# Decoder layer on one core: a new order of the first loads, two runs of unread matmuls, and the cross keys projected after the relative scores

## What was changed

- The input `xT` is the first load of SyncE. The first two weights go by ScalarE's queue, the shift pattern comes third, and the cross-attention's four loads are issued after the last image transfer of the keys. The second queries' and keys' images are written ahead of the stacking of keys 1.
- GpSimd first clears 256 columns of `g_whole`, and TensorE multiplies them three times before the input is waited for. Five more matmuls of 512 columns follow when the first keys' images are written. Nobody reads the products.
- The second half of `q_st` is cleared by ScalarE after it has issued the stacking of keys 0, not by VectorE at the start.
- The cross keys are projected after the last relative group, and have a place of their own in `PAIRS`; only one relative group (before: two) precedes the first unit of maxima.
- GpSimd waits for all four cuts before it adds the far values. The copy of the gate weights moves from behind relative group 14 to behind group 17.

```diff
-REL_FIRST = 2
-PAIRS = ([("rel", n) for n in range(2 * REL_GROUPS)] + [("xv", 0)] + [("unit", q) for q in range(UNITS)] +
+REL_FIRST = 1
+PAIRS = ([("rel", n) for n in range(2 * REL_GROUPS)] + [("kT", 0), ("xv", 0)] + [("unit", q) for q in range(UNITS)] +
...
-            sp.dma_start(cpat[:], shift_rows).then_inc(ld_pattern, 16)
-            sp.dma_start(w_sb[:, 0:2], w_self[:, 0:2]).then_inc(ld_x[0], 16)
             for f in range(2):
                 sp.dma_start(xT_sb[:, :, f * P:(f + 1) * P], xT[:, :, f * P:(f + 1) * P]).then_inc(ld_x[f], 16)
+            sp.dma_start(cpat[:], shift_rows).then_inc(ld_pattern, 16)
...
-            for dst, src in ((ctx_sb[:], ctxT), (xw_sb[:], w_cross), (cols[:], columns),
-                             (rows[:], vectors.partition_broadcast(P))):
-                sp.dma_start(dst, src).then_inc(ld_cross, 16)
...
             stack_queries(0)
-            stack_keys(sp, 1)
             write_queries(1)
             write_keys(1)
+            stack_keys(sp, 1)
             stack_keys(sp, 2)
             stack_queries(1)
             stack_keys(sp, 3)
+            for dst, src in ((ctx_sb[:], ctxT), (xw_sb[:], w_cross), (cols[:], columns),
+                             (rows[:], vectors.partition_broadcast(P))):
+                sp.dma_start(dst, src).then_inc(ld_cross, 16)
...
+            pe.wait_ge(warm_set, 1)
+            for _ in range(3):
+                mm(ps[:, 6, 0:256], g_whole[:, 0:P], g_whole[:, 0:256], start=True, stop=True)
             pe.wait_ge(ld_x[0], 16 * 2)
...
-            pe.wait_ge(ld_cross, 16 * N_CROSS)
-            for n in range(2):
-                mm(ps[:, KT_BANK[n], :], xw_sb[:, WK, :], ctx_sb[:, n * 512:(n + 1) * 512],
-                   start=True, stop=True).then_inc(kT_ready, 1)
...
+            pe.wait_ge(k_out[0], 16)
+            for _ in range(5):
+                mm(ps[:, 6, :], w_sb[:, WO, :], w_sb[:], start=True, stop=True)
+
+            def cross_keys():
+                pair_free("kT", 0)
+                pe.wait_ge(ld_cross, 16 * N_CROSS)
+                for n in range(2):
+                    mm(ps[:, bank_of("kT", 0) + n, :], xw_sb[:, WK, :], ctx_sb[:, n * 512:(n + 1) * 512],
+                       start=True, stop=True).then_inc(kT_ready, 1)
...
-            pe.wait_ge(kT_copied, 2)
...
                 elif REL_FIRST + u == 2 * REL_GROUPS:
+                    cross_keys()
+                elif REL_FIRST + u == 2 * REL_GROUPS + 1:
                     cross_projection()
...
+            act.dma_start(w_sb[:, 0:2], w_self[:, 0:2]).then_inc(ld_x[0], 16)
             upper(0, q_part[:, 0, IMAGE.index(0), :])
...
-            act.wait_ge(ld_cross, 16 * N_CROSS)
-            for n in range(2):
-                act.wait_ge(kT_ready, n + 1)
-                run(kT[:, n * 512:(n + 1) * 512], ps[:, KT_BANK[n], :], ACT.Identity,
-                    bias=cols[:, COL_XBK:COL_XBK + 1]).then_inc(kT_copied, 1)
             stack_keys(act, 0)
+            run(q_st[:, 1].rearrange("p h e k b -> p (h e k b)").bitcast(F32),
+                vw[:, V_RUN:V_RUN + 1].to_broadcast([P, H * P * B // 2]), ACT.Copy).then_inc(zeros_set, 1)
...
-                if n == 14:
+                if n == 17:
                     copy_gate_weights()
+            copy_cross_keys()
+            copy_shift(AHEAD // G - 2)
             copy_cross_values()
-            copy_shift(AHEAD // G - 2)
...
+            gp.memset(g_whole[:, 0:256], 0.0).then_inc(warm_set, 1)
             gp.memset(vw_at[:, :, :, :, DK:VC], 1.0)
...
             pool.wait_ge(ld_relv, 16 * 2)
+            pool.wait_ge(parts_done, len(CUTS))
...
-            for f in range(2):
-                v.memset(q_st[:, f].rearrange("p h e k b -> p (h e k b)").bitcast(F32), 0.0).then_inc(zeros_set, 1)
+            v.memset(q_st[:, 0].rearrange("p h e k b -> p (h e k b)").bitcast(F32), 0.0).then_inc(zeros_set, 1)
```

More of the change, by code:

```diff
@@ L238, in build @@
         q32_copied, far_ready, far_masked = sem("q32_copied"), sem("far_ready"), sem("far_masked")
-        pattern_set = sem("pattern_set")
+        pattern_set, warm_set = sem("pattern_set"), sem("warm_set")
         zeros_set = sem("zeros_set")
@@ L282, in build @@
         CUT_BANK = (0, 1, 2, 7)
-        KT_BANK = (3, 6)
         N_STACK = SLOTS
@@ L454, in pair_free @@
                     pe.wait_ge(rel_copied, m + 1)
+                elif kind == "kT":
+                    pe.wait_ge(kT_copied, 2)
                 elif kind == "xv":
@@ L817, in _, with copy_cross_keys @@
                     ACT.Copy).then_inc(v_copied, 1)
-            act.wait_ge(ld_cross, 16 * N_CROSS)
-            for n in range(2):
-                act.wait_ge(kT_ready, n + 1)
-                run(kT[:, n * 512:(n + 1) * 512], ps[:, KT_BANK[n], :], ACT.Identity,
-                    bias=cols[:, COL_XBK:COL_XBK + 1]).then_inc(kT_copied, 1)
-            stack_keys(act, 0)
+            stack_keys(act, 0)
+            run(q_st[:, 1].rearrange("p h e k b -> p (h e k b)").bitcast(F32),
+                vw[:, V_RUN:V_RUN + 1].to_broadcast([P, H * P * B // 2]), ACT.Copy).then_inc(zeros_set, 1)
+            def copy_cross_keys():
+                act.wait_ge(ld_cross, 16 * N_CROSS)
+                for n in range(2):
+                    act.wait_ge(kT_ready, n + 1)
+                    run(kT[:, n * 512:(n + 1) * 512], ps[:, bank_of("kT", 0) + n, :], ACT.Identity,
+                        bias=cols[:, COL_XBK:COL_XBK + 1]).then_inc(kT_copied, 1)
             def copy_cross_values():
```

## The computation

```python
def _L0_attn_ref(x, Wq, Wk, Wv, Wo, b_o, rel_k_emb, rel_v_emb):
    Q = (x @ Wq.T).reshape(B, S, H, dk)      # K, V alike
    rel_idx = jnp.clip(pos[None, :] - pos[:, None], -MAX_REL, MAX_REL) + MAX_REL
    rel_k, rel_v = rel_k_emb[rel_idx], rel_v_emb[rel_idx]
    scores = jnp.einsum('bihd,bjhd->bhij', Q, K) * inv_sqrt_dk
    scores = scores + jnp.einsum('bihd,ijd->bhij', Q, rel_k) * inv_sqrt_dk
    attn = jax.nn.softmax(scores, axis=-1)
    ctx = jnp.einsum('bhij,bjhd->bihd', attn, V) + jnp.einsum('bhij,ijd->bihd', attn, rel_v)
    return ctx.reshape(B, S, D) @ Wo.T + b_o

x = _layernorm(x + _L0_attn_ref(...))
x = _layernorm(x + _L0_xattn_ref(x, ctx_1024, ctx_1024, mask, ...))   # k, v = projections of ctx_1024
x = _layernorm(x + _L0_ffn_ref(x, ...))                               # 128 -> 512 -> 512 -> 512 -> 128
```

## Baseline

| what | before |
|---|---|
| median of 3 runs (lowest to highest) | 255.8 us (254.56 to 256.0) |
| profiled execution: its own time / its span | 254.72 / 252.9 us |
| busy in the span: PE, DVE, ACT, POOL | 201.8, 165.1, 125.7, 89.3 us |
| first row maximum on VectorE starts at | 25.96 us |
| last row maximum ahead of the first score unit ends about | 68.0 us |
| chain that ended last: DVE, PE, ACT, issue, DMA | 40%, 39%, 10%, 4%, 3% |

### One profiled run, no edit

The page is one execution under the profiler, slowest core; times in us unless marked ns, Lnnn a source line. Parts: engine busy times, 40 slices in busy tenths (PEclk is TensorE's granted clock), DMA queues, the critical chain, the costliest instruction groups (busy, mean ns, idle before and its releaser), DMA issues.

```text
span 252.9 us, 4804 instructions
## 1 busy us (share of the span) xinstructions
PE 201.8 (80%) x1906; PEld 148.7 (59%) x1906; DVE 165.1 (65%) x353; ACT 125.7 (50%) x197; POOL 89.3 (35%) x149
## 2 busy tenths in 40 slices
PE   1962978777898788992969699666798999889990
PEld 0442755555465666672837576444576888568790
DVE  6994899998999956379674557768354052622505
ACT  2530665772055588554455971544479324564220
POOL 6540022360876474427784222341700020000303
PEclk9995799999579999997699979999799999999998
DMA  5799778401000000050400040200000000000101
GB/s 153 218 226 221 194 191 247 146 3 31 0 5 0 3 18 18 3 165 5 134 34 0 3 166 4 83 0 3 0 0 0 3 1 0 0 0 3 43 0 41
DMA packets 13774, 14.95 MB, mean 59 GB/s; under 512 B 1592, under 2 KB 10936, under 8 KB 13368
## 3 DMA queue, kind: packets, MB, share of 16 engines
q1 hardware_dynamic: 13560, 13.86, 18.9%
q10 hardware_dynamic: 192, 0.79, 1.5%
HBM read 12.34 MB, written 2.29 MB: 58 GB/s over the span
## 4 chain that ended last, share of the span: by engine, by line
DVE 40%; PE 39%; ACT 10%; issue 4%; DMA 3%; SPq 1%; POOL 1%; POOLq 0%; DVEq 0%; ACTq 0%
PE ps L686 13%; DVE mq L1227 13%; PE ps L575 4%; DVE R L1250 4%; DVE mr L1230 3%; DVE q_st L1181 3%; DVE catt L1277 3%; DMA q_st<-q_way 2%; PE ps L530 2%; DVE relt L1265 2%; PE ps L511 2%; PE ps L470 2%; PE ps L671 2%; DVE ps L1247 2%; PE ps L546 2%
## 5 line engine op out<-in xcount | busy, mean ns | idle before, releaser
L1227 DVE TENSOR_REDUCE mq<-ps 128x2 f32<-128x512 f32 x64 | 41.0, 683 | 6.1 <-PE ps L490 6.1
L686 PE MATMUL ps<-hid,h_upper 128*128 128x512 f32 x128 | 42.2, 411 | 3.3 <-DVE hid L1372 1.6
L1090 POOL TENSOR_SCALAR rstd<-mv 128x2 f32<-128x2 f32 x12 | 3.8, 314 | 78.5 <-DVE mv L1320 78.1
L686 PEld LDWEIGHTS ps<-hid,h_upper 128*128 128x128 f32 x128 | 23.7, 193 | 10.9 <-DVE hid L1372 3.0
L857 ACT ACTIVATE poth<-ps 128x512 f32<-128x512 f32 x32 | 19.0, 593 | 21.5 <-DVE ps L1247 18.2
L490 PE MATMUL ps<-k_st,q_st 128*128 128x256 bf16 x128 | 26.2, 310 | 3.2 <-DVE mq L1227 2.5
L686 PE MATMUL ps<-hid,h_lower 128*128 128x512 f32 x64 | 25.3, 395 | 0.0
L842 ACT ACTIVATE R<-ps 128x1024 f32<-128x1024 f32 x16 | 16.1, 1025 | 15.7 <-PE ps L470 15.7
L1250 DVE TENSOR_TENSOR R<-ps,R 128x512 f32<-128x512 f32 x32 | 21.9, 685 | 0.3
L511 PE MATMUL ps<-flat,k_st 128*128 128x128 bf16 x256 | 22.0, 234 | 0.0
L1075 POOL COPY flat<-q_st 128x512 bf16<-128x512 bf16 x32 | 21.3, 671 | 0.0
(11 more groups left out here) (146 smaller groups left out, 423.0 us busy)
## 6 DMA issues: line engine op xcount, KB each, us to landing
k_st<-k_way SPq DMA_DIRECT2D x18, 128.0 KB, 2.9
h_whole<-in_h SPq DMA_DIRECT2D x2, 1024.0 KB, 4.9
q_st<-q_way SPq DMA_DIRECT2D x12, 128.0 KB, 3.3
q_way<-q_part SPq DMA_DIRECT2D x4, 192.0 KB, 4.1
k_way<-k_part SPq DMA_DIRECT2D x4, 192.0 KB, 3.9
k_st<-k_way ACTq DMA_DIRECT2D x6, 128.0 KB, 4.9
slide<-in_relv SPq DMA_DIRECT2D x1, 768.0 KB, 5.4
xT_sb<-in_xT SPq DMA_DIRECT2D x2, 256.0 KB, 3.6
```

The source lines that it names most:

```text
L686: last = mm(ps[:, BANKS[f][o], :], h_part[layer][m][:, c:c + P], hid[f][:, layer, a, k, :], start=(k == 0 and n == 0), stop=(k == NO - 1 a ...
L1227: v.tensor_reduce(mq[:, at, h:h + 2], ps[:, n % 2, :].rearrange("p (h j) -> p h j", h=2), AX.X, ALU.max).then_inc(nat_read, 1)
```

## Forecast, written ahead of the run

The serial head up to the first row maximum was taken as the bound: 7.2 us saved (1.4, 1.5, 2.5, 1.8), less 0.5 and 1.7 added, net about 5, from 255.8 to 250.8 us, range 247.3 to 254.4.

## On the chip

The kernel now needs 1.7% more time.

The change makes the kernel slower: 259.31 us (258.38 to 261.21, 4 runs) against 255.28 us (254.56 to 256.0, 4 runs) in the same comparison, ratio 1.0167 with a 95% interval of 1.01 to 1.0235. That is 4.0 us more where 5 us less were forecast, and outside the predicted range.

A forecast was written before the change was run, and what follows sets the result against it.

The forecast's parts named there:

- VectorE's clearing of the second half holds the first cut; without it 1.4 us are won: Head: the first queries' upper part is ready at 7.96 us but VectorE clears until 9.39; removing that saves 1.4 us.
- The input first and a warm array give 1.5 us: Head, first queries: loading the input first and having TensorE's array warm saves perhaps 1.5 us more.
- Without the cross-attention's loads the last stacking transfer of the queries takes 3.5 to 4 us instead of 6.31; 2.5 us: Head, queries' last stacking transfer: with the cross loads gone from ahead of it, 6.31 us becomes 3.5 to 4, saving 2.5.
- One relative group at full clock saves 1.8 us: From the queries' arrival: two relative groups and first natural scores took 1.86 and 0.85 us; about 0.9 remains, 1.8 saved.
- ScalarE's clearing costs 0.5 us: Head: ScalarE's clearing of the second half starts near 17 us and delays its first copy, costing perhaps 0.5 us.
- The cross keys between the maxima cost 1.7 us: Among the row maxima: the cross keys, moved there, stall VectorE as the cross values do, adding 1.7 us.
- All that the head saves moves the rest forward: After the first row maximum at about 26 us VectorE is back to back with maxima, so head savings shift everything later.
- The other side: gate weights behind group 17 hold back the shifts, and the first scores wait; 257 us: Maxima and first scores wait for later stacking and GpSimd's late shifts, eating 6 to 7 us; 257 us; slower given 0.06.

## Review

### Why the prediction was wrong

The main cause of the slowdown is that instructions of VectorE stand still while GpSimd reads SBUF, in two places on the critical path: the reordering brought the first hold about and made the second longer. In the head, the load of the shift pattern went from first to third, so GpSimd's two pattern copies ran to 13.19 us and not to 9.87, and two operations of the first cut took 2.37 and 3.97 us where they take 0.43 and 0.69. With the pattern loaded first and copied by ScalarE ahead of the cuts and by GpSimd behind them, the first row maximum came 4.5 us earlier and the kernel took 255.8 us, level with the kernel before (ratio 0.9992, where the changed kernel has 1.0167). At the end of the maxima, GpSimd's bias addition (2.34 us) fell over VectorE's last addition of 16 elements, which then took 2.27 us; with only that GpSimd instruction moved later, the addition took 0.18 us and the kernel 256.5 us, ratio 1.0017. (In the kernel before, the same bias addition held an operation in this place for 0.54 us.) With both holds taken away (the pattern copied as just said, the copy of the gate weights back behind group 14) the kernel took 255.1 us, ratio 0.9942: 1.5 us under the kernel before and not 5, so the other steps of the sum fell short too.

The Trainium skill, page "SBUF — State Buffer", section "Who interferes with whom", states this: "A DVE instruction with two SBUF inputs contends with a GpSimd instruction that reads SBUF", that casts and copies can do so too in their two-port modes, and that whichever is issued first keeps the shared ports for its whole instruction. This case agrees: the subtract with two SBUF operands (3.97 us) and the cast (2.37 us) ended only 0.5 and 0.3 us behind the end of a copy, while the subtract from PSUM took its usual 0.69 us in the midst of one. The page also says that reductions never contend; the two maxima under GpSimd's moved bias addition (84.3 to 86.7 us) took 1.28 us as everywhere, but they read PSUM, so no run here tests it for a reduction that reads SBUF.

Step by step:

- *VectorE's clearing of the second half holds the first cut; without it 1.4 us are won.* Wrong, and the step that mattered most. In the kernel before, the clearing ended at 9.39 us and GpSimd's copies at 9.87. The clearing hid a second hold behind it: with it gone and the copies at their old place, the cut's parts were still ready only at 11.1 us, as before (11.12). That the pattern, and with it GpSimd's copies, moved to a later place had no term in the sum at all, and it took the parts to 13.73 us.
- *The input first and a warm array give 1.5 us.* Right in size, ScalarE's first upper part started 1.35 us earlier (6.01 for 7.36), and lost to the same hold: the parts of the first queries were ready at 13.73 us for 11.12.
- *Without the cross-attention's loads the last stacking transfer of the queries takes 3.5 to 4 us instead of 6.31; 2.5 us.* Wrong in its premise. Those loads had all landed at 12.5 us in the kernel before, and that transfer was issued at 17.19, so they were not in its way. In the changed kernel it took 5.7 us from its issue to its landing, and the queues carried 235 GB/s for 239. Now the stacking of the keys lands last; its last transfer took 5.86 us, and 5.54 us when the pattern was copied by ScalarE and the head was 4.5 us shorter. The stacking of the other operand and the writes of the second images ran beside these transfers; that these set their length is not shown.
- *One relative group at full clock saves 1.8 us.* From the queries' arrival to the first maximum it is 1.57 us for 2.32, so 0.75 saved: the keys arrived last. Without any of the unread products the first maximum was 0.45 us later and the kernel took 259.9 us, not distinguishable from 259.3.
- *ScalarE's clearing costs 0.5 us.* It ended at 25.08 us, before the first relative group, and cost nothing on the path.
- *The cross keys between the maxima cost 1.7 us.* The stretch with the cross projections became 1.05 us longer, so the term was too large. Cutting their products from 512 columns to 16 gave nothing (259.5 us), but the cross values behind them then ran at a granted clock of 0.55 to 0.59, and GpSimd's bias addition held VectorE until 72.46 us in any case; the price of the products alone stays open.
- *All that the head saves moves the rest forward.* The rule was right, with the sign reversed: 0.85 us from the head, 1.05 from the cross projections and 1.73 from the longer hold at the end make the first score 3.63 us later, of 4.0 us in the medians.
- *The other side: gate weights behind group 17 hold back the shifts, and the first scores wait; 257 us.* It named the trigger but not what it does. With that copy alone moved back the kernel took 258.0 us (for 259.3, intervals of the ratios overlap); but the late shifts held nothing by themselves, they pushed GpSimd's bias addition over VectorE's.

Behind the first score the profiled execution lost 2.9 us more, nearly all of it between 125 and 205 us, with a granted clock of 0.74 from 120 to 140 us for 0.89 before. It was the slowest of the four (261.2), and in the profiled executions of the other kernels, with the same late stages, this was 1.6 us or less in all but one, itself the slowest of its ten. It is no part of the cause named; why the clock differs there stays open.

### What to carry to other kernels

When an instruction moves on VectorE, or a load moves that starts GpSimd, lay the two engines' timelines side by side: VectorE's casts from SBUF, and its operations with two SBUF operands, can be held for a whole GpSimd instruction, as they were here, and long copies on GpSimd belong where VectorE reads PSUM. A wait that ends the idle time of an engine can hide a second one that ends a little later (here 9.39 and 9.87 us); before a saving is put in the sum, look for the next release behind it. In the chain of waits, an "issue" of some us behind a tiny operation is worth a look at that operation's own duration.

### What the runs showed of the hardware

- In these traces a held VectorE instruction appears as a long one, not as idle time: the same addition of 128x16 took 0.18 and 2.27 us, the same cast 0.43 and 2.37 us. VectorE's clearing, which reads nothing, took 3.47 us both with a GpSimd copy over most of it (before) and without one (after).
- A held cast got its turn between two GpSimd copies that follow each other: in the changed kernel it ended 0.28 us behind the first copy's end, and the second copy took 3.79 us for 3.60. The subtract behind it was then held for the rest of the second copy.
- The clock that unread products win can be lost again before it is of use. In the run with the pattern copied by ScalarE the products were over at 19.15 us, TensorE was idle for 1.89 us, ran a group of 0.61 us and was idle for another 0.61; the granted clock was 0.69 from 22 to 24 us and 0.50 from 24 to 26. In the changed kernel, where they ended at 25.33 and the idle time was 0.31 us, it was 1.00 from 24 to 26 us.
- Less work went with a slower TensorE, in one profiled execution: with the cross keys' products cut to 16 columns, the 16 products of the cross values behind them took 3.32 us at a granted clock of 0.55 to 0.59, and 1.87 us at 1.00 with the full ones.
